# A longer lead of the row maxima over the scores, with a new order of stages and new PSUM banks, in a three-block attention kernel

### Which function is being tuned?

```python
x = _layernorm(x + _L0_attn_ref(x, w_qkv, w_proj))        # 16 heads of 16, rotary q and k
x = _layernorm(x + _L0_xattn_ref(x, ctx, ctx, Wq, bq, Wk, bk, Wv, bv, Wo, bo))  # 16 heads of 16, biases
x = _layernorm(x + _L0_ffn_ref(x, ...))                   # two layers: window attention, 8 heads of 64, and MLP
# the core of the first two:
attn = softmax(einsum('bhqd,bhkd->bhqk', q, k))
out = einsum('bhqk,bhkd->bhqd', attn, v)
```

### Which lines change?

`LAG` goes from 11 to 16: the maxima run 16 steps, a whole batch, ahead of the scores. The stages of the self and the cross batches get new places, the tail's stages (`LAST_STEP`) move by ten slots of half a step, which is the five steps that the pipeline now ends later, and the string of PSUM banks is a new one. No instruction's shape, engine or count is changed.

```diff
--- before.py
+++ after.py
@@ -18,7 +18,7 @@
 NV = 2 * NB
 NU = 4 * NB
 NEG = -3.0e38
-LAG = 11
+LAG = 16
 def f(ap):
@@ -31,36 +31,36 @@
 SELF_ORDER = (
-    (0, "ot_out", (0,), 1), (0, "ot", (0,), 1), (4, "maxtr", (1,), 1), (5, "negmax", (1,), 1), (6, "collect", (0,), 2), (7, "rope", (0, 0), -1),
-    (8, "mix_sum", (0, 0), -1), (9, "mix_sum", (0, 1), -1), (12, "sums", (), 2), (13, "rope", (0, 1), -1), (13, "rope_out", (0, 0), -1),
-    (14, "out_lo", (1,), 3), (14, "heads_lo", (0, 0), -1), (14, "mix", (1, 0), -1), (16, "mix", (1, 1), -1), (16, "rstd", (1,), 4),
-    (17, "rope_out", (0, 1), -1), (18, "stack", (1,), 0), (26, "ot", (1,), 1), (26, "rope", (1, 0), -1), (27, "out_hi", (1,), 3), (29, "inv", (), 2),
-    (31, "rope", (1, 1), -1), (31, "stats", (1,), 4), (32, "heads_hi", (0, 0), -1), (32, "rope_out", (1, 0), -1), (35, "rope_out", (1, 1), -1),
-    (38, "ot_out", (1,), 1), (39, "collect", (1,), 2), (40, "heads_hi", (0, 1), -1), (42, "maxrows", (0,), 0), (43, "proj", (0,), 3),
-    (44, "mix_sum", (1, 0), -1), (47, "norm", (0,), 4), (48, "ot", (2,), 1), (48, "heads_lo", (0, 1), -1), (48, "negmax_out", (0,), 0),
-    (49, "res", (0,), 3), (49, "norm", (1,), 4), (50, "mix_sum", (1, 1), -1), (50, "proj", (1,), 3), (51, "res", (1,), 3), (52, "negmax", (0,), 0),
-    (52, "maxtr", (0,), 0), (52, "heads_lo", (1, 0), -1), (52, "heads_lo", (1, 1), -1), (53, "scale", (0,), 2), (54, "heads_hi", (1, 0), -1),
-    (58, "inv_out", (), 2), (60, "rstd", (0,), 3), (62, "scale", (1,), 2), (62, "out_lo", (0,), 2), (62, "spread", (), 2), (63, "ot_out", (2,), 1),
-    (66, "stack", (0,), -1), (68, "val", (0,), -1), (68, "heads_hi", (1, 1), -1), (71, "ot", (3,), 1), (73, "ot_out", (3,), 1), (74, "val", (1,), -1),
-    (74, "val_out", (0,), -1), (74, "stats", (0,), 3), (76, "val_out", (1,), -1), (79, "maxrows", (1,), 0), (83, "out_hi", (0,), 2),
-    (84, "negmax_out", (1,), 0), (85, "mix", (0, 0), -2), (86, "tr", (0,), -2), (87, "tr", (1,), -2), (87, "mix", (0, 1), -2),
-    (87, "tr_hi", (0,), -2), (87, "tr_hi", (1,), -2), (88, "tr_lo", (0,), -2), (89, "tr_lo", (1,), -2),
+    (0, "ot_out", (3,), 2), (2, "val", (1,), 0), (4, "sums", (), 2), (4, "val_out", (0,), 0), (4, "val_out", (1,), 0), (5, "tr", (0,), -1),
+    (5, "ot", (3,), 2), (5, "heads_lo", (0, 0), -1), (6, "tr_hi", (0,), -1), (6, "tr_hi", (1,), -1), (7, "tr_lo", (0,), -1), (8, "tr", (1,), -1),
+    (8, "tr_lo", (1,), -1), (13, "rope", (0, 0), -1), (13, "mix", (1, 1), -1), (15, "out_hi", (0,), 3), (16, "stats", (1,), 4),
+    (16, "out_lo", (1,), 3), (17, "out_hi", (1,), 3), (18, "rope", (0, 1), -1), (18, "rope_out", (0, 0), -1), (20, "heads_lo", (0, 1), -1),
+    (20, "rope", (1, 0), -1), (22, "negmax_out", (1,), 1), (25, "rope_out", (0, 1), -1), (25, "rope", (1, 1), -1), (25, "rope_out", (1, 0), -1),
+    (28, "negmax", (1,), 1), (28, "maxtr", (1,), 1), (28, "rope_out", (1, 1), -1), (29, "mix_sum", (1, 0), -1), (29, "ot", (0,), 1),
+    (32, "mix_sum", (1, 1), -1), (34, "heads_lo", (1, 0), -1), (34, "collect", (0,), 2), (39, "heads_lo", (1, 1), -1), (40, "heads_hi", (0, 0), -1),
+    (40, "inv", (), 2), (41, "collect", (1,), 2), (41, "ot_out", (0,), 1), (43, "ot_out", (1,), 1), (43, "heads_hi", (0, 1), -1),
+    (44, "stack", (0,), -1), (50, "inv_out", (), 2), (53, "ot", (1,), 1), (53, "rstd", (1,), 4), (54, "norm", (1,), 4), (56, "maxrows", (0,), 0),
+    (61, "rstd", (0,), 3), (62, "negmax_out", (0,), 0), (65, "heads_hi", (1, 0), -1), (66, "scale", (0,), 2), (66, "heads_hi", (1, 1), -1),
+    (74, "proj", (0,), 3), (74, "scale", (1,), 2), (74, "out_lo", (0,), 2), (75, "norm", (0,), 3), (76, "spread", (), 2), (77, "mix", (0, 0), -2),
+    (78, "ot", (2,), 1), (80, "proj", (1,), 3), (80, "res", (0,), 3), (82, "negmax", (0,), 0), (82, "maxtr", (0,), 0), (82, "maxrows", (1,), 0),
+    (83, "res", (1,), 3), (84, "mix", (0, 1), -2), (89, "mix", (1, 0), -2), (89, "mix_sum", (0, 0), -2), (90, "mix_sum", (0, 1), -2),
+    (91, "val", (0,), -1), (91, "ot_out", (2,), 1), (92, "stack", (1,), -1), (93, "stats", (0,), 3),
 )
 CROSS_ORDER = (
-    (1, "ot_out", (3,), 2), (1, "maxrows", (1,), 1), (3, "collect", (0,), 2), (5, "ot_out", (0,), 1), (5, "heads_hi", (1, 1), 0),
-    (8, "heads_lo", (1, 1), 0), (9, "maxtr", (1,), 1), (10, "out_lo", (1,), 3), (11, "negmax", (1,), 1), (12, "negmax_out", (1,), 1),
-    (13, "stack", (1,), 0), (14, "tr", (0,), -1), (15, "tr", (1,), -1), (15, "tr_hi", (0,), -1), (15, "tr_hi", (1,), -1), (17, "sums", (), 2),
-    (17, "tr_lo", (0,), -1), (17, "tr_lo", (1,), -1), (19, "load_ctx", (), -1), (22, "add_bo", (), 0), (22, "ot", (1,), 1), (25, "bias1", (0, 0), -1),
-    (26, "ctx_lo", (0,), -1), (27, "out_hi", (1,), 3), (30, "ctx_lo", (1,), -1), (30, "collect", (1,), 2), (31, "bias1", (0, 1), -1),
-    (31, "bias1_out", (0, 0), -1), (32, "bias1_out", (0, 1), -1), (34, "inv_out", (), 2), (35, "maxrows", (0,), 0), (37, "heads_hi", (0, 0), -1),
-    (39, "ot_out", (1,), 1), (43, "ctx_hi", (0,), -1), (43, "heads_lo", (0, 0), -1), (43, "inv", (), 2), (43, "proj", (0,), 3),
-    (46, "ctx_hi", (1,), -1), (47, "scale", (0,), 2), (47, "ot", (2,), 1), (48, "heads_lo", (0, 1), -1), (49, "proj", (1,), 3),
-    (50, "negmax_out", (0,), 0), (50, "res", (0,), 3), (50, "heads_lo", (1, 0), -1), (51, "res", (1,), 3), (51, "negmax", (0,), 0),
-    (52, "maxtr", (0,), 0), (56, "bias1", (1, 0), -1), (56, "heads_hi", (0, 1), -1), (57, "stats", (0,), 3), (61, "bias1", (1, 1), -1),
-    (61, "bias1_out", (1, 0), -1), (64, "spread", (), 2), (66, "bias1_out", (1, 1), -1), (67, "val", (0,), -1), (68, "rstd", (0,), 3),
-    (70, "heads_hi", (1, 0), -1), (71, "out_hi", (0,), 2), (72, "ot", (3,), 1), (73, "val_out", (0,), -1), (74, "val", (1,), -1),
-    (75, "stack", (0,), -1), (76, "val_out", (1,), -1), (83, "scale", (1,), 2), (83, "stats", (1,), 3), (84, "norm", (0,), 3), (85, "rstd", (1,), 3),
-    (86, "ot_out", (2,), 1), (92, "norm", (1,), 3), (95, "ot", (0,), 0), (95, "out_lo", (0,), 2),
+    (1, "val", (0,), 0), (6, "scale", (1,), 3), (6, "ot", (3,), 2), (7, "stats", (0,), 4), (7, "spread", (), 3), (7, "val", (1,), 0),
+    (7, "val_out", (0,), 0), (9, "val_out", (1,), 0), (9, "stack", (1,), 0), (12, "ctx_lo", (0,), -1), (12, "tr", (0,), -1), (12, "sums", (), 2),
+    (13, "tr_hi", (0,), -1), (13, "tr_lo", (0,), -1), (13, "tr_hi", (1,), -1), (14, "tr", (1,), -1), (14, "tr_lo", (1,), -1),
+    (14, "ctx_lo", (1,), -1), (17, "norm", (0,), 4), (17, "stats", (1,), 4), (18, "bias1", (0, 0), -1), (21, "maxrows", (0,), 0),
+    (21, "bias1_out", (0, 0), -1), (21, "bias1", (0, 1), -1), (22, "bias1_out", (0, 1), -1), (23, "negmax_out", (1,), 1), (23, "rstd", (1,), 4),
+    (26, "out_lo", (0,), 3), (26, "collect", (0,), 2), (27, "inv_out", (), 2), (29, "ot", (0,), 1), (32, "ctx_hi", (0,), -1), (36, "negmax", (1,), 1),
+    (37, "maxtr", (1,), 1), (38, "norm", (1,), 4), (43, "ctx_hi", (1,), -1), (45, "heads_lo", (0, 0), -1), (47, "out_lo", (1,), 3),
+    (47, "heads_lo", (0, 1), -1), (48, "ot_out", (0,), 1), (52, "out_hi", (0,), 3), (53, "ot", (1,), 1), (53, "out_hi", (1,), 3),
+    (55, "heads_hi", (0, 0), -1), (55, "bias1", (1, 0), -1), (59, "heads_hi", (0, 1), -1), (59, "stack", (0,), -1), (59, "heads_lo", (1, 0), -1),
+    (60, "heads_lo", (1, 1), -1), (61, "bias1_out", (1, 0), -1), (61, "bias1", (1, 1), -1), (62, "inv", (), 2), (64, "bias1_out", (1, 1), -1),
+    (65, "heads_hi", (1, 0), -1), (70, "maxrows", (1,), 0), (75, "negmax_out", (0,), 0), (76, "ot_out", (1,), 1), (77, "ot", (2,), 1),
+    (78, "ot_out", (2,), 1), (80, "maxtr", (0,), 0), (81, "load_ctx", (), -2), (81, "negmax", (0,), 0), (84, "ot_out", (3,), 1),
+    (84, "scale", (0,), 2), (85, "heads_hi", (1, 1), -1), (86, "proj", (0,), 3), (87, "add_bo", (), -2), (91, "proj", (1,), 3), (91, "res", (0,), 3),
+    (94, "rstd", (0,), 3), (94, "res", (1,), 3), (95, "collect", (1,), 2),
 )
@@ -74,19 +74,19 @@
 LAST_STEP = (
-    (22, "spread", (NV - 3,)), (22, "ot_out", (NV - 2, 2)), (22, "load_consts", ()), (22, "load_qkv", (0, None)),
...
+    (32, "spread", (NV - 3,)), (32, "ot_out", (NV - 2, 2)), (32, "load_consts", ()), (32, "load_qkv", (0, None)),
...
 )
@@ -280,24 +280,24 @@
 BANKS = (
-    "01245670124567012456701567204156720417204516720451672045617204526417051407514027514620754126075406715240657412067541026754176451"
...
+    "01245670124561274052761405214076540726154072615407261540726154072615407276154027615476154716450246075142076154675146257267526750"
...
 )
```

More of the change, by code:

```diff
@@ L87 @@
-    (52, "proj", (NV - 2, 1)), (48, "res", (NV - 2, 1)), (48, "stats", (NV - 2, 1)), (48, "rstd", (NV - 2, 1)), (48, "norm", (NV - 2, 1)),
-) + tuple((35 + k if k < 4 else 41 + k, "split_qkv", (0, k)) for k in range(10)) + (
-    (53, "ot_out", (NV - 1, 2)), (53, "collect", (NV - 1, 0)),
+    (32, "spread", (NV - 3,)), (32, "ot_out", (NV - 2, 2)), (32, "load_consts", ()), (32, "load_qkv", (0, None)),
+    (34, "ot", (NV - 2, 3)), (35, "ot_out", (NV - 2, 3)), (35, "sums", (NV - 2,)), (35, "collect", (NV - 2, 0)), (35, "collect", (NV - 2, 1)),
```

(43 more changed lines are left out.)

### What did one profiled run look like?

The page is one execution under the profiler, slowest core; times in us unless marked ns, Lnnn a source line. Parts: engine busy times, 40 slices in busy tenths (PEclk is TensorE's granted clock), DMA queues, the critical chain, the costliest instruction groups (busy, mean ns, idle before and its releaser), DMA issues.

```text
span 2101.9 us, 47112 instructions
## 1 busy us (share of the span) xinstructions
PE 2009.2 (96%) x15216; PEld 1465.4 (70%) x15216; DVE 1663.8 (79%) x3989; ACT 1481.0 (70%) x3418; POOL 1351.8 (64%) x1378
## 2 busy tenths in 40 slices
PE   5999999999999999789999998999899999999997
PEld 4445555555555554368989887888688898887887
DVE  7888888888888889478888886565488888886775
ACT  2688888888888888557777776554377777775443
POOL 3445566544444443778989885554488888875775
PEclk8899999999999999899999999999999999999999
DMA  4233333433333335256554553100355545551211
GB/s 136 82 110 115 115 106 116 129 120 111 115 115 126 134 136 173 73 120 146 109 129 101 117 111 100 57 16 1 85 110 110 128 104 117 109 117 50 65 59 46
DMA packets 191083, 216.30 MB, mean 103 GB/s; under 512 B 24128, under 2 KB 117056, under 8 KB 190848
## 3 DMA queue, kind: packets, MB, share of 16 engines
q1 hardware_dynamic: 188288, 204.90, 36.1%
q0 software_dynamic: 2560, 8.39, 1.1%
HBM read 47.14 MB, written 29.89 MB: 37 GB/s over the span
## 4 chain that ended last, share of the span: by engine, by line
PE 86%; DVE 6%; POOL 2%; ACT 2%; SPq 2%; issue 2%; DMA 1%; POOLq 0%; ACTq 0%; DVEq 0%
PE PS L685 11%; PE PS L522 11%; PE PS L524 10%; PE PS L523 10%; PE PS L669 10%; PE PS L654 5%; PE PS L775 5%; PE PS L799 5%; PE PS L784 4%; PE PS L590 4%; PE PS L759 2%; PE PS L636 2%; PE PS L702 2%; SPq L1565 2%; DVE MX L1102 1%
## 5 line engine op out<-in xcount | busy, mean ns | idle before, releaser
L1102 DVE TENSOR_REDUCE MX<-PS 128x1 f32<-128x512 f32 x1024 | 641.9, 682 | 96.0 <-PE PS L654 92.7
L927 ACT ACTIVATE PT<-PS 128x512 f32<-128x512 f32 x1024 | 552.3, 614 | 93.0 <-PE PS L669 90.3
L669 PE MATMUL PS<-QS,KS 64*128 64x512 f32 x1024 | 365.8, 436 | 6.7 <-ACT PT L927 4.7
L654 PE MATMUL PS<-KS,QS 64*128 64x512 f32 x1024 | 350.9, 432 | 4.2 <-DMA KS<-HL 0.9
L669 PEld LDWEIGHTS PS<-QS,KS 64*128 64x128 f32 x1024 | 164.3, 185 | 251.9 <-issue 216.3
L1472 POOL TENSOR_TENSOR PB<-PB,RC 128x512 f32<-128x512 f32 (+1 forms) x256 | 273.2, 1077 | 53.9 <-DVE RC L1224 53.9
L685 PE MATMUL PS<-PT,VP 128*17 128x512 f32 x2048 | 270.3, 600 | 4.1 <-ACT OT L934 3.2
L988 ACT ACTIVATE PB<-PB,NMf 128x256 f32<-128x256 f32 (+1 forms) x512 | 245.5, 490 | 12.4 <-DVE NMf L1215 12.1
L1215 DVE CUSTOM_DVE_ANT_0 PB<-PS,mk 128x256 f32<-128x256 f32 (+1 forms) x512 | 178.3, 386 | 62.1 <-PE PS L775 55.8
L1452 POOL TENSOR_TENSOR RI<-RI,mhalf 128x8 f32<-128x8 f32 x128 | 212.8, 1662 | 10.7
L654 PEld LDWEIGHTS PS<-KS,QS 64*128 64x128 f32 x1024 | 168.3, 187 | 48.0 <-issue 36.5
(11 more groups left out here) (188 smaller groups left out, 4797.0 us busy)
## 6 DMA issues: line engine op xcount, KB each, us to landing
qT<-QN SPq DMA_DIRECT2D x384, 128.0 KB
kT<-kT SPq DMA_DIRECT2D x256, 128.0 KB
od<-OT SPq DMA_DIRECT2D x64, 256.0 KB, 2.7
QS<-HL SPq DMA_DIRECT2D x96, 128.0 KB
KS<-HL SPq DMA_DIRECT2D x96, 128.0 KB
QS<-HL SPq DMA_DIRECT2D x48, 256.0 KB
KS<-HL SPq DMA_DIRECT2D x48, 256.0 KB
OC<-od SPq DMA_DIRECT2D x32, 256.0 KB
```

What stands on the lines that cost most here:

```text
L654: pe.matmul(PS[:, bank, :], QS[rows, s, h // 2, qt * P:(qt + 1) * P], KS[rows, s, h // 2, :], start=True, stop=True).then_inc(fills("amax" ...
L669: pe.matmul(PS[:, bank, :], KS[rows, s, pair, kt * P:(kt + 1) * P], QS[rows, s, pair, :], start=True, stop=True).then_inc(fills("score", v ...
L927: act.activation(PT[:, kt % 2, 2 * i + half], PS[:, TURNS["score", vb, g, kt, half, i][0], :], ACT.Exp).then_inc(drains("score", vb, g, kt ...
L1102: dve.tensor_reduce(MX[:, vb % 2, h // 8, qt, c:c + 1], PS[:, TURNS["amax", vb, h, qt][0], :], AX, ALU.max).then_inc(drains("amax", vb, h, ...
```

### How fast was the old version?

| | |
|---|---|
| time, median of 3 runs | 2111.68 us (2103.74 to 2112.29) |
| profiled execution, its own time | 2103.74 us |
| span of the profile | 2101.9 us |
| TensorE busy | 2009.2 us, 96% |
| VectorE busy | 1663.8 us, 79% |
| ScalarE busy | 1481.0 us, 70% |
| GpSimd busy | 1351.8 us, 64% |

### Faster or slower?

The kernel now needs 1.3% more time.

| | before | after |
|---|---|---|
| time, median of four runs each | 2109.68 us | 2135.75 us |
| profiled execution, its own time | 2103.74 us | 2138.61 us |
| span of that profile | 2101.9 us | 2136.8 us |

The changed kernel takes 26.1 us more: ratio 1.013, 95% interval 1.0107 to 1.0152. The two profiled executions lie 35 us apart, because the one of before is its fastest; so the stages that changed are compared one by one.

A forecast was written before the change was run, and what follows sets the result against it. It took TensorE, VectorE and ScalarE to share the head's limit step by step. Ramps net of saved steps, plus 6.0 us, and the new order, 4 us, gave about plus 10 us: 2121 us, range 2096 to 2143 us.

The forecast's parts named there:

- what bounds the steps: Head phase: steps without a projection paced by tile readers, 2.59 us; half a projection adds up to 1.66 us, TensorE bound.
- the rear ramp: Behind the head, where only scores run: five more steps at 1.96 us, 9.8 us longer.
- the steps saved: Between the ramps: five steps running both maxima and scores go away, 5 x 3.16 = 15.8 us less.
- the front ramp: Head start, where only maxima run: five more steps at 2.41 us, 12.0 us longer.
- the term for the new order: Head batches: about 9 us for self batches, partly taken back by new banks, cross batches about unchanged; put at 4 us.
- The rival on the faster side: Whole head: longer lead frees maxima-to-scores waits, 1.5 us from each of 16 batches, 2094 us; over 0.5% faster, chance 0.28.

### Why the prediction had the direction and missed the size

The prediction said slower by about 10 us, 2121 us; the kernel before took 2109.68 us, the changed one 2135.75 us, 26.1 us more. Term by term:

**Right: what bounds the steps.** It was said that a step with no inserted TensorE work goes at the pace of the engines that read the tiles, about 2.6 us, and one with a projection at TensorE's. The changed kernel's empty steps take 2.63 us and most of its steps with one value or bias projection 3.5 to 3.6 us. TensorE's busy share does not tell a fast batch from a slow one: it is busy 49.95 us of 50 us in a self batch of the kernel before and 52.70 us of 53 us in one of the changed kernel. The Trainium skill ("Trainium Kernel Development and Optimization", section "Performance Expectations") calls matmul busy time a bad metric because matmuls are pipelined; these two batches agree.

**Right: the rear ramp and the steps saved.** Five more steps in which only scores run were put at 9.8 us; they took 10.4. The five steps fewer in which maxima and scores both run were put at minus 15.8 us, which is right at the old pace.

**Mis-sized: the front ramp.** This step of the sum failed by 6.6 us. It was put at 12.0 us for five steps, five times the 2.41 us in which VectorE reduces four maxima tiles. From the first maxima tile to the first score the changed kernel took 44.7 us against 26.1, so 18.6. The prediction counted 20 more tiles and no waiting. VectorE in fact reduced 64 tiles before the first score against 40, because in the kernel before it was still four behind when the scores began, after 44 maxima tiles: 24 tiles at 0.60 us are 14.4 us. And it waited more for TensorE, since part of the first batch's value projection and the second batch's transposes now stand between the first maxima. VectorE's timeline in the changed kernel (start, us, instruction, idle before):

```profile
40.06 2.48 DVE L1102 TENSOR_REDUCE MX<-PS 128x1 f32<-128x512 f32 x4 [1.73 <-PE PS L654]
42.47 1.28 DVE L1072 TENSOR_TENSOR xT<-PS,xT 128x512 fp32r<-128x512 f32 x2
43.66 2.48 DVE L1102 TENSOR_REDUCE MX<-PS 128x1 f32<-128x512 f32 x4
47.14 2.48 DVE L1102 TENSOR_REDUCE MX<-PS 128x1 f32<-128x512 f32 x4 [1.01 <-PE PS L654]
50.35 28.79 DVE L1102 TENSOR_REDUCE MX<-PS 128x1 f32<-128x512 f32 x48 [0.72 <-PE PS L654]
79.66 1.29 DVE L1102 TENSOR_REDUCE MX<-PS 128x1 f32<-128x512 f32 x2 [0.52 <-PE PS L654]
```

1.73 + 1.01 + 0.72 + 0.52 = 3.98 us of waiting, against two waits of 0.41 us in the same ramp before, are 3.2 us more; with the 14.4 us that is 17.6 of the 18.6 us.

That the ramps come from the lead and not from order or banks is shown by other kernels. With leads of 11, 12, 13 and 16 steps, under old and new orders and two kinds of bank strings, the front ramp took 25 to 29, 30.5 to 32, 34 and 42.5 to 45 us, the rear one 40 to 41.5, 43 to 44, 44 and 51 to 53 us: 3.7 and 2.1 us a step.

**The step that failed most: the term for the new order.** It was put at 4 us: 9 us for the self batches, because each of them has two more steps without inserted TensorE work, nothing for the cross batches, because they "keep about as many such steps as before", and part of it taken back by the new banks. Nothing was read from a row for that last part. Measured, the stretch in which maxima and scores both run took 773.8 us for 240 steps, against 773.6 us for 245: 3.224 us a step against 3.158, so 240 x 0.066 = 15.9 us, and the five steps saved bought nothing. The mean of five self batches went from 51.0 to 53.0 us, a cross batch from 50.95 to 51.5 us. The two counts of empty steps were right (6 to 8 in a self batch, 6 and 6 in a cross batch); what they were taken to cost was not.

The self batch pays in the six steps that follow each other with inserted work, 3.54, 3.75, 3.81, 4.22, 4.88 and 4.15 us, 24.35 us; before, that work lay in eight steps of 27.4 us with empty steps between them. Two empty steps at 2.6 us more make 29.55 us, 2.2 us above. Counting empty steps at 0.63 us of lost TensorE time each gave 1.3 us. Of the 2.2 us, 1.4 lie in two of the six steps, that of the transposes (3.81 us, 3.16 before) and that of the first rope (4.22 us, 3.49 before). With another string of banks, made by a rule, these two steps of the changed kernel still took 3.80 and 4.21 us, so it is not the new string alone that slows them. In the kernel before, that rule's string left the first rope's step at 3.49 us but took the transposes' to 3.53 us. The `pv` (exponentials times values, one per step) that bound them, with the transposes and the first rope between, in the changed kernel (3.80 and 4.24 us from `pv` to `pv`; start, us, instruction):

```profile
294.28 1.05 PE L685 MATMUL PS<-PT,VP 128*17 128x512 f32 x8
...
296.32 0.59 PE L570 MATMUL PS<-ident,X 64*128 64x64 f32 x8
...
298.08 1.05 PE L685 MATMUL PS<-PT,VP 128*17 128x512 f32 x8
...
300.25 1.68 PE L590 MATMUL PS<-xT,W 64*128 64x512 f32 x12
...
302.32 1.05 PE L685 MATMUL PS<-PT,VP 128*17 128x512 f32 x8
```

and in the kernel before (3.18 and 3.49 us):

```profile
276.45 1.05 PE L685 MATMUL PS<-PT,VP 128*17 128x512 f32 x8
...
279.63 1.05 PE L685 MATMUL PS<-PT,VP 128*17 128x512 f32 x8
...
285.61 1.05 PE L685 MATMUL PS<-PT,VP 128*17 128x512 f32 x8
...
287.16 1.54 PE L590 MATMUL PS<-xT,W 64*128 64x512 f32 x12
...
289.10 1.05 PE L685 MATMUL PS<-PT,VP 128*17 128x512 f32 x8
```

VectorE's timeline in the changed kernel, at the same place:

```profile
298.10 1.29 DVE L1072 TENSOR_TENSOR xT<-PS,xT 128x512 fp32r<-128x512 f32 x2 [0.71 <-ACT xT L872]
```

The second transposes start at 296.32 us, VectorE waits for ScalarE's part of `xT` and writes its own until 299.39, and the first rope, which reads it, starts at 300.25. In the kernel before 16 places lay between these two stages instead of 5. That this chain costs the 1.4 us is argued, not tested.

A cross batch lost about 0.5 us without losing an empty step. Its two query projections now share a step: 5.14 us, and 2.59 us for the next, 7.73 us together, where two steps with one each took 3.49 + 3.61 = 7.10 us. In the kernel before, with projections pushed together in pairs, lead and banks unchanged, a pair cost more: two steps that had taken 6.98 us took 4.88 + 3.08 = 7.96 us, and the kernel 2133.7 us against 2108.2 us.

**The main cause.** The changed kernel is slower because its ramps are 29.0 us longer (18.6 in front, 10.4 behind; 28.1 us with the head's earlier start, 26.1 us in the median times), while the stretch between them, with five steps fewer to do, takes 773.8 us as before (773.6). A steady 3.158 us a step would have returned 15.8 us. Against the forecast of about 10 us, the order came out 11.9 us dearer, the front ramp 6.6 us and the rear one 0.6 us. Why the steps are slower is shown in part: the first six batches hold 10.3 of the 14.9 us lost over fourteen. Crowding costs time in the old kernel, 25.5 us for 30 pairs. In the changed kernel two tries to take it apart gained nothing: moving one projection of each cross batch out of its pair made it 14 us slower, where TensorE waited 5.5 us for a bank of the pair and the rest is not accounted for, and spreading four rope projections over four steps, with banks by a rule, gave 2198.1 us against 2195.6 us. How the 15.9 us divide between crowding, the exposed chain from the transposes to the first rope and the banks is open; a kernel that puts only these two stages further apart was not tried.

**Not seen at all: what the lead does to the order.** In the kernel before, a lead of one step more, with only four stages behind the scores moved along, was expected to cost 2.5 us and cost 35 us (2142.65 us against 2107.47 us). Most score tiles also came into other banks by it, so not all of this need be the lead's. ScalarE's copy of a batch's values waits for the last `pv` of the batch two before, 1.69 us in the step shown by the trace, and the exponentials behind it wait too; that step went from 2.7 us to 4.0 in the self and 4.4 us in the cross batches, 20 us over fourteen batches. The Trainium skill ("PSUM — Partial Sum Buffer", section "Engine vs sequencer instructions") calls ScalarE's queue a strict FIFO; the trace agrees. With 16 steps of lead the value projection and its copies stand 23 to 30 places later than they did, and transposes, ropes and heads between them and the next batch's maxima. That the lead forces at least part of the crowding is argued from this wait; whether a third value buffer would allow an even order at this lead was not tried.

The rival on the faster side was that a longer lead frees waits from maxima to scores everywhere. There were hardly any to free: in the kernel before, the largest group of TensorE's waits between 100 and 850 us is 1.1 us in total (total, times, longest us):

```profile
PE PS L669 <- ACT PT L927: 1.1, 1, 1.1
```

### What carries over to other kernels?

A longer lead in a software pipeline is paid at both ends, here 5.8 us a step of lead, and gets back only one step at the steady pace, 3.16 us; it pays only where the trace shows waits that the lead would remove. Before lengthening it, list which double buffers it keeps occupied longer, because the stages that refill them must move too and may crowd into what is left. When VectorE and ScalarE are 82 to 87% busy and TensorE is shown at 99%, as in the self batches here, look at the time of each kind of step and of the steps behind it, not at busy shares, and treat order of stages, queue order of DMAs and bank string as one thing: changing the order or the string alone cost 14 to 60 us here.

### What did the hardware show that was not expected?

- The choice among seven PSUM banks alone moved the time by 32 us (2109.7 to 2141.8 us) and by 60 us (2135.8 to 2195.6 us), with no stage moved and every engine's work the same.
- Of two kernels with the same lead and the same banks, the one with `spread` behind `stack` in SyncE's list and five more stages a step later took 64 us more (2206.6 us against 2142.7 us). SyncE computes nothing, but its `collect` waited 135.9 us for GpSimd in the slower one and 41.3 us in the faster. Which of the two differences counts for how much was not separated.
- In the longer front ramp the granted clock of TensorE stood at 0.50 from 63 to 81 us, its lower level of 1.2 GHz, while it did mostly maxima tiles at VectorE's pace, 13.4 of its 16.6 us busy, against 0.82 in the same stretch before, where the scores had begun:

```profile
63.00:81.00 18.00, 16.64 (x53) 9.15 (x52) 17.43 (x29) 1.82 (x3) 6.64 (x8) 0.50 0.30 99
```

It is the kernel after, columns busy us (instructions) of PE, PEld, DVE, ACT and POOL, then granted clock, DMA share and GB/s. VectorE was busy for 17.43 of the 18 us, so the lower clock can have cost this stretch little.
